# A graph kernel's sort by type: the 400-column one-hots shared among GpSimd, VectorE and ScalarE

**Profile.** One profiled execution on the slowest core, in us unless ns is written; L12 is line 12 of the kernel. 1 busy time (PEld: TensorE's weight loads), 2 busy tenths in 40 slices (PEclk: granted clock), 3 DMA queues, 4 the chain that ended last, 5 costly groups with the idle time before them and its releaser, 6 DMA issues.

```text
span 3441.5 us, 64743 instructions
## 1 busy us (share of the span) xinstructions
PE 2521.5 (73%) x10738; PEld 1661.2 (48%) x10739; DVE 3055.8 (89%) x13389; ACT 2198.8 (64%) x6002; POOL 2453.9 (71%) x1732
## 2 busy tenths in 40 slices
PE   2665766777678888888867777777777775878777
PEld 1223655555566666666633333333333332656565
DVE  8998778888889999999869999999999998767777
ACT  2995233323333333333359999999999996777777
POOL 0002887767787777878768888888888885767776
PEclk7998888888899999999989999999999998888999
DMA  9701456666655555555545454545545453989998
GB/s 364 282 0 34 81 104 149 143 142 151 134 105 105 102 105 101 107 101 106 92 121 192 174 195 171 189 177 183 183 176 190 171 189 132 299 289 295 304 306 264
DMA packets 308089, 576.91 MB, mean 168 GB/s; under 512 B 32095, under 2 KB 188034, under 8 KB 307982
## 3 DMA queue, kind: packets, MB, share of 16 engines
q1 hardware_dynamic: 212366, 419.40, 35.6%
q0 software_dynamic: 95616, 156.31, 23.5%
HBM read 316.70 MB, written 258.88 MB: 167 GB/s over the span
## 4 chain that ended last, share of the span: by engine, by line
DVE 47%; issue 22%; PE 12%; DMA 9%; POOL 5%; DVEq 3%; ACT 1%; POOLq 1%; SPq 0%; ACTq 0%
DVE best L1163 7%; DVE zone_c L1170 6%; DVE w L1170 6%; DMA agg<-msg,sidx 5%; PE banks L1569 4%; DMA w<-hs,gidx 3%; PE banks L1469 3%; DVE zone_c L1198 3%; DVE zone_c L859 2%; DVE zone_c L1048 2%; DVE stats L894 2%; DVE zone_c L1050 2%; DVE zone_c L1052 2%; DVE zone_c L861 2%; PE banks L1411 2%
## 5 line engine op out<-in xcount | busy, mean ns | idle before, releaser
L1541 PE MATMUL banks<-w,hT 128*128 128x512 f32 x1568 | 761.9, 643 | 252.2 <-ACT hT L1324 247.1
L666 POOL DMA_INDIRECT agg<-msg,sidx x400 | 666.2, 1665 | 200.1 <-issue 116.8
L654 POOL DMA_INDIRECT rows_in<-in_x,gidx x400 | 426.2, 1065 | 435.8 <-DVE gidx L910 305.3
L1541 PEld LDWEIGHTS banks<-w,hT 128*128 128x128 f32 x1568 | 311.8, 204 | 644.3 <-issue 507.3
L1411 PE MATMUL banks<-pick,h 128*128 128x128 f32 x1600 | 287.1, 307 | 312.9 <-ACT h L1215 216.1
L1198 DVE SCALAR_TENSOR_TENSOR zone_c<-banks,rdeg,zone_c 128x256 f32 x784 | 379.4, 484 | 149.3 <-PE banks L1569 114.2
L1569 PE MATMUL banks<-w,zone_c 128*128 x1568 | 405.5, 419 | 134.4 <-POOLq L741 89.8
L1469 PE MATMUL banks<-w,hT 128*128 x1600 | 480.3, 428 | 17.9 <-issue 16.5
L1233 ACT COPY msg<-banks 128x256 f32<-128x256 f32 x400 | 148.0, 370 | 509.4 <-PE banks L1480 491.9
L733 POOL DMA_INDIRECT w<-hs,gidx x392 | 371.4, 947 | 138.2 <-issue 97.0
L1411 PEld LDWEIGHTS banks<-pick,h 128*128 128x128 f32 x1600 | 256.5, 215 | 375.9 <-issue 353.7
(11 more groups left out here) (228 smaller groups left out, 5846.9 us busy)
## 6 DMA issues: line engine op xcount, KB each, us to landing
out_rows<-zone_c SPq DMA_DIRECT2D x196, 512.0 KB, 2.7
agg<-bias SPq DMA_DIRECT2D x2, 25344.0 KB, 97.3
zone_c<-agg SPq DMA_DIRECT2D x98, 512.0 KB, 6.1
hs<-zone_c SPq DMA_DIRECT2D x98, 512.0 KB, 3.6
zone_c<-out_rows SPq DMA_DIRECT2D x98, 512.0 KB, 6.3
rows_in<-in_x SPq DMA_DIRECT2D x97, 512.0 KB, 5.3
keyrow<-key_rows SPq DMA_DIRECT2D x100, 320.0 KB, 4.0
zone_c<-bucket_rows SPq DMA_DIRECT2D x28, 448.0 KB
```

The costliest lines, as they stand in the source:

```text
L654: pool.indirect_dma_start(out=rows_in[p][:, j, :], out_offset=None, in_=x[:, :], in_offset=bass.IndirectOffsetOnAxis(ap=gidx[p][:, j:j + 1 ...
L666: pool.indirect_dma_start(out=agg[:, :], out_offset=bass.IndirectOffsetOnAxis(ap=sidx[p][:, j:j + 1], axis=0), in_=msg[p][:, j * D:(j + 1) ...
L1541: last = mm(bank[4 + j][:, :], hT[p][:, c, j * P:(j + 1) * P], w1[:, c, :], start=(c == 0), stop=(c == KC - 1))
```

**Starting point.**

- median of three runs: 3439.34 us
- profiled execution: 3443.16 us, span 3441.5 us
- the 98 groups, first to last instruction: about 60 to 303 us of the span
- in 150 to 200 us: VectorE busy: 49.28 us of 50
- in 150 to 200 us: ScalarE busy: 46.64 us of 50
- in 150 to 200 us: TensorE busy: 31.03 us of 50, granted clock 1.00
- in 150 to 200 us: GpSimd busy: 0.00 us of 50
- one ScalarE pass over 400 columns (median): 620 ns
- one VectorE one-hot of 400 columns (median): 318 ns
- one product of 128 by 400 columns (median): 332 ns

**Reference program.**

```python
def _L0_gnn_ref(x, edge_index, edge_type, weight, bias):
    xt = jnp.einsum('ni,rio->rno', x, weight)
    messages = xt[edge_type, col]
    out = jax.ops.segment_sum(messages, row, num_segments=num_nodes)
    return jax.nn.relu(out + bias)

def reference(x, src, dst, edge_type_8, ...):
    h = jnp.maximum(_layernorm(x, axis=-1), 0.0)
    x = x + _L0_gnn_ref(h, edge_index, edge_type_8, L0_gnn_weight, L0_gnn_bias)
    h = jnp.maximum(_layernorm(x, axis=-1), 0.0)
    x = x + _L1_gnn_ref(h, L1_gnn_W_self, L1_gnn_W_neigh, src, dst)   # top-32 of 256, mean over edges
    return x
```

**Patch.** GpSimd gets a loop over the 98 groups ahead of its other work, in which it makes the 400-column one-hot of tile 1 in even groups and of tiles 1 and 2 in odd groups, from the same fields and into the same buffers. VectorE makes only that of tile 0, ScalarE those of tiles 2 and 3 in even groups and of tile 3 in odd ones. TensorE waits for a third semaphore before a group's products.

```diff
+            def slot_hots(b, r, p):
+                wait_from(pool, hot_used, b - 1, b, 2)
+                wait_alone(pool, fields_done, b + 1)
+                for j in range(1, 2 + p):
+                    last = nc.gpsimd.tensor_scalar(one_tile[p][:, j, :], iota_h[:, 0:SLOTS],
+                                                   fields4[p][:, j, SLOT_TILE:SLOT_TILE + 1], None, ALU.is_equal)
+                last.then_inc(slot_pool, 1)
+
+            pipeline(pool, NB, (slot_hots, 0))
+
...
-                    if j < B // 2:
+                    if j == 0:
                         v.tensor_scalar(one_tile[p][:, j, :], iota_h[:, 0:SLOTS], f[SLOT_TILE], None, ALU.is_equal)
...
-                for j in range(B // 2, B):
+                for j in range(2 + p, B):
                     last = nc.scalar.activation(near_slot[:, p * 2 + j - B // 2, :], iota_h[:, 0:SLOTS], ACT.Abs,
                                                 bias=fields4[p][:, j, SLOT_TILE:SLOT_TILE + 1], scale=-1.0)
...
-                for j in range(B // 2, B):
+                for j in range(2 + p, B):
                     last = nc.scalar.activation(one_tile[p][:, j, :], near_slot[:, p * 2 + j - B // 2, :], ACT.Relu,
                                                 bias=ones[:, 0:1], scale=-1.0)
...
                 pe.wait_ge(hot, b + 1)
                 pe.wait_ge(slot_hot, b + 1)
+                pe.wait_ge(slot_pool, b + 1)
```

More of the change, by code:

```diff
@@ L381, in graph_layers @@
         slot_hot = sem("slot_hot")
+        slot_pool = sem("slot_pool")
         keyT_done = sem("keyT_done")
```

**Outcome.** Slower: a run takes 0.74% more time than it did.

The kernel after took 3466.11 us (median of four, 3460.84 to 3468.99) against 3441.26 us before on the same chips: a ratio of 1.0074, 95% interval 1.0058 to 1.0090, so about 25 us slower. It was forecast to be slower, but by 113 us.

A forecast was written before the change was run, and what follows sets the result against it. VectorE was taken to bound the sort stage: 125 to 147 us of GpSimd holds less 23 us saved is 102 to 124 us, so 3439 + 113 = 3552 us, range 3415 to 3590.

The forecast's parts named there:

- the side right: Whole kernel: slower by over 0.2%, chance 0.72; likeliest total 3552 us.
- VectorE sets the pace of the sort stage: Sort stage, 98 groups: VectorE's instructions follow without a gap, a group starting 2.46 us after the last.
- By work alone: Sort stage: VectorE would still set the pace, about 2.23 us a group, and the stage would lose 23 us.
- the size of that hold: Sort stage: each GpSimd operation holds VectorE 0.85 to 1.0 us, three per two groups, adding 125 to 147 us.
- way to the other side: Sort stage: GpSimd costs only the 0.16 us stretch, or interleaves; total 3416 us; faster by over 0.2%, chance 0.24.

**Why the prediction had the side right and the size wrong.**

The prediction said that VectorE sets the pace of the sort stage, a group of four tiles every 2.46 us, and that taking one 400-column one-hot from it saves 0.23 us a group. That held. VectorE was busy 49.3 us of 50 before and after, and with GpSimd's one-hots left out of the changed kernel a group took 2.237 us against 2.468 us, 0.231 us less, 22 us over the stage. By work alone the change was worth what was said.

It said that a GpSimd compute operation would hold up VectorE's fast half-precision one-hots. That held too, and it is the main cause of the outcome: the kernel is 25 us slower because each GpSimd one-hot costs VectorE 0.30 us, and 1.5 of them a group (one and two in turn) cost 0.453 us where 0.231 us are saved. 97 x (0.453 - 0.231) = 21.5 us of the 24.1 us between the profiled spans. Three runs close the other ways. Operations of the same size added to the kernel before, in buffers of their own that nobody waits for, cost 40.3 us, all of it in the stage, or 0.277 us each; so it is neither TensorE's products waiting for a third engine nor a shared buffer. The changed kernel without GpSimd's operations had no loss at all. And with VectorE's column numbers read from PSUM in f32, in the kernel with the added operations, all its one-hots kept one duration (393 to 411 ns) beside the same GpSimd operations, and groups with one and with two of them took 3.84 and 3.83 us; so it is VectorE's fast half-precision form between SBUF and SBUF that is held up; whether the place of the column numbers or their type decides stays open. The changed kernel with a single GpSimd one-hot in every group took 3448.18 us against 3444.42 us, a ratio of 1.0009 (0.9999 to 1.0019), and 2.518 us a group: even one operation takes back all that it gives.

The step that failed is the size of that hold. The prediction expected a GpSimd operation to hold VectorE "for nearly its whole length", 0.85 to 1.0 us of an estimated 1.1 us, and added 125 to 147 us. GpSimd's operation lasted 1.30 us, longer than estimated, but held VectorE for 0.28 to 0.30 us only. Operations over 128 columns lasted 0.615 us, nearly half of 1.30, and held it 0.098 us each, near 128/400 of 0.277 us: the hold goes with the columns moved, about 0.7 ns each, and not with the time that GpSimd is busy. In the rest of its 1.30 us VectorE's one-hots start every 0.22 us as if alone. With 0.30 us in the same sum, 49 x 3 x 0.30 - 23 = 21 us, the forecast would have been 3460 us.

The prediction took its evidence from a later sort in the kernel before, where a VectorE one-hot lasted 0.47 us in place of 0.31 while GpSimd was in an indirect DMA's descriptors. It read the duration alone. That one-hot starts at 1501.43 us, and the next row of VectorE shows that nothing was lost:

```profile
1501.65 0.31 DVE L1050 TENSOR_SCALAR zone_c<-iota_h,fields 128x128 f16<-128x128 f16 x1
```

The next start comes 0.22 us later, on time. A kernel with GpSimd memsets added shows the same: a one-hot of 0.60 us, the next start on time, and a group of 2.466 us as before. So this row was no ground for a lost time of any length, and as far as the right side rested on it, it was luck.

The prediction's way to the other side, that GpSimd's operation interleaves between VectorE's and the whole saving shows, 3416 us, described the overlap better than the forecast did; it missed that the small part which does not overlap is above the saving of 0.23 us. That saving was small because a 400-column one-hot costs VectorE hardly more than a 128-column one: in the kernel before both start 0.22 to 0.23 us after the one ahead.

The page "SBUF — State Buffer" of the Trainium skill, section "Who interferes with whom", says that whoever of GpSimd and a two-port VectorE mode comes first has the shared ports for its whole instruction and the other fully blocks. The runs agree that VectorE's fast form and GpSimd collide. They differ on for how long: VectorE lost 0.28 to 0.30 us to a 1.3 us operation, and GpSimd's operation lasted 1.30 us beside the fast one-hots and 1.28 us beside those from PSUM, so GpSimd lost hardly anything. Here the measurement decides.

**What to carry to other kernels.**

Before work goes from VectorE to GpSimd, compare what VectorE saves (here 0.23 us for 400 half-precision columns) with what GpSimd's operation will take from VectorE's fast SBUF-to-SBUF instructions (here 0.28 to 0.30 us): where VectorE is in its fast form and sets the pace, even work on an otherwise idle GpSimd wasn't free here. Read the toll from the spacing of starts, and not from single durations, which also stretch where nothing is lost. Where VectorE read the column numbers from PSUM in f32, the toll was absent, and such an offload can be judged by work alone.

**What the runs showed of the hardware.**

- A GpSimd tensor_scalar over 400 half-precision columns lasts 1.30 us and moves VectorE's next fast one-hot by 0.28 to 0.30 us; over 128 columns by 0.10 us.
- A GpSimd memset of 400 half-precision columns lasts 431 ns (median) and stretches a one-hot from 0.31 to 0.60 us, but the next starts on time and the group stays at 2.466 us.
- VectorE's one-hots of 128 columns from PSUM in f32 took 402 ns in place of 309, and showed no stretch beside GpSimd (393 to 411 ns).
- In the node stage of the kernel after, VectorE's replacements of the maxima over 256 f32 columns ran beside long f32 operations of GpSimd and showed no stretch of 0.2 to 0.3 us either, as the instructions view of one of their lines says. No run without GpSimd's operations there was made, so a small or constant cost isn't excluded:

```profile
L1181 DVE MATCH_REPLACE8 zone_c<-best,zone_c x784: 398/407/420, 1794.3 to 2916.5; 128x256 f32<-128x256 f32 x196
```
